# State-space loop: the skip term as a diagonal matmul, the gate on VectorE from PSUM, and four shared products a block

## The diff under test

`SHARED` gets four steps in place of three. ScalarE makes a diagonal matrix of `D_param` for each block by scaling the identity (two buffers). TensorE begins each block's sum with this matrix times `u`, two f32 matmuls of 512 columns, and the identity matmuls all accumulate behind it. VectorE's instruction in the next block's third step now multiplies the finished PSUM sum by silu(z) in place of adding the skip term, and GpSimd's gate is gone. The next block's sum waits for this gated product. At the end of the last block two instructions per half become one.

```diff
-SHARED = (4, 9, 14)
+SHARED = (4, 8, 11, 14)
...
# GpSimd
-            def gate(k):
-                pool.wait_ge(sem("m_yd"), k + 1)
-                pool.wait_ge(sem("m_zs"), k + 1)
-                pool.tensor_tensor(m_u[:, k, :], m_u[:, k, :], m_zs, ALU.mult).then_inc(sem("m_yg"), 1)
...
-                if n == 4 and k >= 1:
-                    gate(k - 1)
...
# ScalarE
+            def skip_weights(k):
+                if k >= 2:
+                    act.wait_ge(sem("m_y"), DST * (k - 2) + 1)
+                act.activation(m_skip[:, k % 2, :], ident[:, :], ACT.Copy, scale=mpar[:, k, 5:6])\
+                    .then_inc(sem("m_skip"), 1)
+
+            skip_weights(0)
             for u in range(NK * DST):
                 k, n = u // DST, u % DST
+                if n == 10 and k < NK - 1:
+                    skip_weights(k + 1)
...
# TensorE
             def add_state(u):
                 k, n = u // DST, u % DST
+                if n == 0:
+                    pe.wait_ge(sem("m_u"), k + 1)
+                    pe.wait_ge(sem("m_skip"), k + 1)
+                    if k >= 1:
+                        pe.wait_ge(sem("m_yg"), k)
+                    for c in range(2):
+                        pe.matmul(ps[:, 4 + c, :], m_skip[:, k % 2, :], m_u[:, k, c * HALF:c * HALF + HALF],
+                                  start=True, stop=False)
                 pe.wait_ge(sem("m_hc"), u + 1)
-                if u == 0:
-                    pe.wait_ge(sem("m_u"), 1)
-                elif n == 0:
-                    pe.wait_ge(sem("m_yd"), k)
                 for c in range(2):
                     last = pe.matmul(ps[:, 4 + c, :], ident[:, :], m_hc[u % 3][:, c * HALF:c * HALF + HALF],
-                                     start=(n == 0), stop=(n == DST - 1))
+                                     start=False, stop=(n == DST - 1))
                 last.then_inc(sem("m_y"), 1)
...
# VectorE
-            def skip(k):
+            def gated(k):
                 dve.wait_ge(sem("m_y"), DST * (k + 1))
-                dve.scalar_tensor_tensor(out=m_u[:, k, :], in0=m_u[:, k, :], scalar=mpar[:, k, 5:6], in1=pair(4),
-                                         op0=ALU.mult, op1=ALU.add).then_inc(sem("m_yd"), 1)
+                dve.wait_ge(sem("m_zs"), k + 1)
+                dve.tensor_tensor(m_u[:, k, :], pair(4), m_zs, ALU.mult).then_inc(sem("m_yg"), 1)
...
                 if n == 2 and k:
-                    skip(k - 1)
+                    gated(k - 1)
...
             for c in range(2):
                 dve.wait_ge(sem("m_y_last"), c + 1)
-                after(dve.scalar_tensor_tensor(out=m_u[:, k, cs[c]], in0=m_u[:, k, cs[c]], scalar=mpar[:, k, 5:6],
-                                               in1=ps[:, 4 + c, :], op0=ALU.mult, op1=ALU.add))
-                dve.tensor_tensor(m_u[:, k, cs[c]], m_u[:, k, cs[c]], m_zs[:, cs[c]], ALU.mult)\
+                dve.tensor_tensor(m_u[:, k, cs[c]], ps[:, 4 + c, :], m_zs[:, cs[c]], ALU.mult)\
                     .then_inc(sem("m_yg_last"), 1)
```

More of the change, by code:

```diff
@@ L93, in program @@
         qb_half = sb("qb_half", [128, 2, 2])
+        m_skip = sb("m_skip", [128, 2, 128])
         a_log = sb("a_log", [128, NK, DST])
```

## What the kernel has to compute

```python
x = repeat(x); x = silu(conv1d(x) + conv_b)            # u: 512 channels x 1024 tokens
delta = softplus(dtl @ W_dt.T + 2 * b_dt)
# per token t, channel d and state n (16 states):
state = exp(delta * A[:, n]) * state + (delta * u) * B_t[n]
y     = sum over n of state * C_t[n]
y     = y + u * D_param                                # the skip term
y     = y * silu(z)                                    # the gate
return y @ W_out.T
```

## Where the time went without the edit

| what | value |
|---|---|
| median of 3 runs | 981.67 us (979.06 to 982.18) |
| the profiled execution: time, span | 984.25 us, 982.5 us |
| the four loop blocks begin at (product delta*u, L1562) | 38.48, 96.25, 158.89, 220.91 us |
| PE busy over the whole span | 854.3 us (87%) |
| DVE busy | 577.1 us (59%) |
| ACT busy | 441.6 us (45%) |
| POOL busy | 280.0 us (28%) |

### One profiled run, no edit

One profiled execution on the slowest core, in us unless ns is written; L12 is line 12 of the kernel. 1 busy time (PEld: TensorE's weight loads), 2 busy tenths in 40 slices (PEclk: granted clock), 3 DMA queues, 4 the chain that ended last, 5 costly groups with the idle time before them and its releaser, 6 DMA issues.

```text
span 982.5 us, 12423 instructions
## 1 busy us (share of the span) xinstructions
PE 854.3 (87%) x5114; PEld 517.2 (53%) x5114; DVE 577.1 (59%) x706; ACT 441.6 (45%) x653; POOL 280.0 (28%) x128
## 2 busy tenths in 40 slices
PE   6688796886988899999999999998998889998665
PEld 3233332332454466666667666665884656666423
DVE  3799899899980333334225545448854443346674
ACT  3864565644416655555552212225553222222476
POOL 0189798898830000000000000001059920000000
PEclk9899899898999999999999999999699999999789
DMA  8566766569934000000000510030000000000001
GB/s 316 155 169 174 192 160 163 150 173 236 244 95 172 0 1 1 1 1 1 1 1 1 222 73 0 1 129 3 3 2 1 1 2 1 1 1 1 1 6 37
DMA packets 20264, 70.94 MB, mean 72 GB/s; under 512 B 3216, under 2 KB 4880, under 8 KB 18960
## 3 DMA queue, kind: packets, MB, share of 16 engines
q1 hardware_dynamic: 20208, 70.16, 24.3%
HBM read 66.34 MB, written 3.41 MB: 71 GB/s over the span
## 4 chain that ended last, share of the span: by engine, by line
PE 58%; DVE 11%; ACT 11%; DMA 7%; POOL 6%; issue 6%; SPq 0%; POOLq 0%; DVEq 0%; ACTq 0%
PE ps L1056 11%; PE ps L1144 11%; PE ps L1219 6%; PE ps L1203 5%; DMA region_b<-m_rows 4%; PE ps L1103 3%; POOL region_c L407 3%; PE ps L1125 3%; DMA region_c<-m_rows 3%; ACT region_c L652 2%; PE ps L1061 2%; DVE region_c L1574 2%; POOL region_b L407 2%; PE ps L897 2%; DVE ps L1569 2%
## 5 line engine op out<-in xcount | busy, mean ns | idle before, releaser
L1144 PE MATMUL ps<-region_c 128*128 128x256 f32 x512 | 122.0, 386 | 2.3 <-ACT region_c L652 2.3
L1144 PEld LDWEIGHTS ps<-region_c 128*128 128x128 f32 x512 | 99.2, 194 | 39.3 <-issue 24.5
L407 POOL TENSOR_TENSOR region_c<-region_c,region_b 128x1024 f32<-128x1024 f32 x42 | 102.9, 2457 | 56.7 <-DVE region_c L1574 52.5
L424 POOL TENSOR_TENSOR x<-x,region_a 128x2048 f32<-128x2048 f32 x1 | 4.5, 4526 | 384.7 <-DVE xn L1483 384.7
L945 PE MATMUL ps<-region_c,ident 128*128 128x512 f32 x168 | 88.1, 652 | 16.4 <-DVE region_c L1548 8.2
L1574 DVE TENSOR_TENSOR_SCAN region_c<-region_c,ps 128x1024 f32<-128x1024 f32 x43 | 97.8, 2282 | 1.2
L1651 DVE COPY region_b<-ps 128x512 f32<-128x512 f32 x32 | 21.3, 688 | 98.8 <-PE ps L1114 98.8
L1569 DVE TENSOR_TENSOR ps<-ps,region_c 128x1024 f32<-128x1024 f32 x52 | 63.1, 1214 | 7.4 <-PE ps L933 7.2
L1056 PE MATMUL ps<-xnT,region_c 128*128 128x512 f32 x128 | 62.7, 620 | 4.0 <-ACT region_c L652 4.0
L652 ACT ACTIVATE region_c<-ps 128x512 f32<-128x512 f32 x64 | 34.1, 597 | 66.1 <-PE ps L1125 66.1
L1056 PE MATMUL ps<-xnT,region_a 128*128 128x512 f32 x128 | 62.4, 610 | 0.8 <-ACT region_c L624 0.8
(11 more groups left out here) (224 smaller groups left out, 1576.4 us busy)
## 6 DMA issues: line engine op xcount, KB each, us to landing
region_b<-m_rows SPq DMA_DIRECT2D x43, 512.0 KB, 4.9
region_c<-m_rows SPq DMA_DIRECT2D x21, 512.0 KB, 4.7
xn<-m_brows SPq DMA_DIRECT2D x12, 512.0 KB, 4.3
region_a<-in_x_wo SPq DMA_DIRECT2D x2, 2048.0 KB, 12.8
m_rows<-region_b SPq DMA_DIRECT2D x4, 512.0 KB, 5.3
region_a<-in_x_wq SPq DMA_DIRECT2D x8, 256.0 KB, 7.4
region_b<-in_f_fc SPq DMA_DIRECT2D x1, 2048.0 KB, 8.3
region_b<-in_f_proj SPq DMA_DIRECT2D x1, 2048.0 KB, 12.9
```

Source lines behind the costliest of these rows:

```text
L407: pool.tensor_tensor(m_hc[u % 3], m_h[u % 3], m_cb[u % 3], ALU.mult).then_inc(sem("m_hc"), 1)
L1144: last = pe.matmul(tiles2(2 * (it // 4) + t // 2)[:, t % 2, :], o_T[:, a, 128 * t:128 * t + 128], wvo[:, 4 * (it % 4) + a, :], start=(it % ...
```

## On the chip

Change in run time: +0.84%.

| kernel | median, us | ratio to before, 95% interval |
|---|---|---|
| before | 981.92 (979.06 to 983.64) | 1 |
| changed | 990.69 (989.55 to 993.93) | 1.0084 [1.0059, 1.011] |

A forecast was written before the change was run, and what follows sets the result against it. VectorE was taken to set the loop's pace, held up by TensorE and GpSimd at fixed places. Block terms of +2.4, +2.5, +2.6 and +0.7 us, less 1 at the end, gave +7 us: 988.5 us, range 983.5 to 993.

The forecast's parts named there:

- The step on the queue behind the gate: TensorE behind its wait for VectorE: skip matmuls take the slow first place, queue grows about 1.9 us in last three blocks.
- The step on GpSimd's order: GpSimd ahead of the select: two products before the softplus step, where one lay; select starts at 207.5 against 204.7 us.
- The block sums: Loop's four blocks: +2.4, +2.5, +2.6 us for the three with a select, +0.7 for the last; 8.2 us together.
- The rival: Loop: GpSimd catches up, added matmuls fit in TensorE's wait, VectorE savings count nearly whole; 976 us, chance of faster 0.08.
- the 4.9 and 1 us of saved VectorE work: VectorE: one product of about 1.23 us removed per block, 4.9 in four; one instruction per half at loop's end, about 1.

## Looking back

### Why the prediction came true, and where its steps were off

The prediction was 988.5 us, slower, in a range of 983.5 to 993. The kernel takes 990.69 us against 981.92. The two costs that it named are both found, in the places that it named; but the sum for the blocks came so near in part by luck, since it was too high for the first two blocks and too low for the fourth.

**Main cause.** Each block's sum on TensorE may begin only when VectorE has read the old one. In the changed kernel two f32 matmuls for the skip term stand right behind that wait. TensorE has then been idle for 4.05 us, its granted clock is 0.50, and in the third block the pair takes 3.75 us; the first states and then the row of B that VectorE needs for the sixth step queue behind them. With the same matmuls issued ahead of the eighth state, and the same work on every engine, the kernel took 983.73 us, 7.0 us less and level with the kernel before (ratio 1.001 [0.9991, 1.003]). With three products on GpSimd the same move was worth 6.8 us by the medians (987.28 to 980.47 us, on two chips) and 0.83% by the ratios to the kernel before. VectorE's waits ahead of its products fell by 5.1 us with the move (12.3 to 7.2), and the span by 5.1 us. A second, smaller cost is the place of the four products on GpSimd: with the skip matmuls late, the kernel with products at steps 4, 8, 11 and 14 took 983.73 us, and with three products at steps 4, 9 and 14 it took 980.47 us.

**The step on the queue behind the gate** said that it would grow by 1.9 us in each of the last three blocks, the warm time of the pair, since the slow first place was taken over from the first state. It held in kind. VectorE's wait grew by 1.56 us in the third block (2.67 to 4.23) and by 1.95 in the fourth (0.66 to 2.61), but only by 0.51 in the second (3.27 to 3.78). The second and the fourth block, first before and then in the changed kernel:

```profile
118.91 1.23 DVE L1569 TENSOR_TENSOR ps<-ps,region_c 128x1024 f32<-128x1024 f32 x1 [3.27 <-PE ps L933]
...
240.97 1.23 DVE L1569 TENSOR_TENSOR ps<-ps,region_c 128x1024 f32<-128x1024 f32 x1 [0.66 <-PE ps L933]
```

```profile
120.03 1.23 DVE L1576 TENSOR_TENSOR ps<-ps,region_c 128x1024 f32<-128x1024 f32 x1 [3.78 <-PE ps L936]
...
247.74 1.23 DVE L1576 TENSOR_TENSOR ps<-ps,region_c 128x1024 f32<-128x1024 f32 x1 [2.61 <-PE ps L936]
```

In the second block TensorE's instructions were short again sooner after the wait than before: the first two groups of four took 3.48 and 2.10 us, against 3.75 and 3.04. Again before and then changed:

```profile
110.14 3.75 PE L945 MATMUL ps<-region_c,ident 128*128 128x512 f32 x4 [4.10 <-DVE region_c L1548]
113.68 3.04 PE L945 MATMUL ps<-region_b,ident 128*128 128x512 f32 x4
```

```profile
110.75 3.48 PE L948 MATMUL ps<-region_c,m_skip 128*128 128x512 f32 x4 [4.05 <-DVE region_c L1556]
114.02 2.10 PE L952 MATMUL ps<-region_c,ident 128*128 128x512 f32 x4
```

The first block, which waits for no gate, was given nothing by this step and still stood 0.59 and 0.31 us for rows from TensorE, where it had stood for none.

**The step on GpSimd's order** said that nine instructions in a row would end at 207.5 us on the clock of the kernel before, and that the select of the third block would start there. In the changed kernel they ran from 188.33 to 209.54 us, with one gap of 0.32 us, and the select started at 209.67. The block began 2.24 us later than before, so on the clock of the kernel before the select started at 207.43. The saved product ahead of it saved nothing, as was said. The kernel before with only four products in place of three, at steps 4, 8, 11 and 14, took 1.0049 [1.0024, 1.0073] of its time: the saving of the fourth product is lost with nothing else changed. How much of the 0.49% is the order is open, since 4.6 us of the traced execution are one select that took 8.01 us.

**The block sums** were +2.4, +2.5, +2.6 and +0.7 us, less 1 us at the end. Measured in the traces: +1.53, +1.57, +2.65 and +2.16, and -1.28 at the end. Three terms were mis-sized. In the first block GpSimd had waited 2.99 us for a DMA ahead of the softplus, and in the changed kernel it waited only 1.57 us at that place, so part of the added product fell into time that had been idle:

```profile
61.45 2.37 POOL L407 TENSOR_TENSOR region_b<-region_c 128x1024 f32<-128x1024 f32 x1 [2.99 <-DMA region_b<-m_rows]
```

```profile
59.45 2.36 POOL L403 TENSOR_TENSOR region_b<-region_c 128x1024 f32<-128x1024 f32 x1 [1.57 <-DVE region_c L1581]
```

In the second block the queue behind the gate grew by 0.51 us and not by 1.9, as told above. The fourth block was sized without ScalarE's order. Its copy of GpSimd's product for step 8 stands behind silu(z), a table load and the next decay:

```profile
257.20 1.02 ACT L584 ACTIVATE region_c<-ps 128x1024 f32<-128x1024 f32 x1 [9.59 <-PE ps L900]
258.24 1.28 ACT L460 ACT_TABLE_LOAD   x1
259.53 1.14 ACT L553 ACTIVATE region_a<-region_c,a_log 128x1008 f32<-128x1008 f32 x1
260.57 1.01 ACT L559 ACTIVATE ps<-xn 128x1024 f32<-128x1024 f32 x1
```

The scan waited 3.43 us for it, where it waited 1.45 us at this place with three products, with the skip matmuls early or late. With the products moved to steps 4, 7, 9 and 14 it was 1.89 us.

**The rival**, that GpSimd catches up, the matmuls fit in, and the 4.9 and 1 us of saved VectorE work count, failed in both halves. Only the 1 us at the end came (1.28 in the traces). The saved products never counted, not even with the skip matmuls late and the products at steps 4, 7, 9 and 14: with the skip matmuls late the kernel took 980.88 us with these four products and 980.47 with three, although VectorE has 4.4 us less to do with four. VectorE is busy most of the loop but not its only bound. From the first half of the third block to some 4 us into the fourth GpSimd runs, without a gap, for 34.48 us before and 34.47 us after, and TensorE holds VectorE up in the first half of the blocks; what VectorE saves inside such stretches it waits. Columns as in a table by stretch: stretch, length, GpSimd's busy time, clock, DMA; the kernel before and then the changed one:

```profile
190.76:225.24 34.48, 34.48 (x15) 0.95 0.65 171
```

```profile
195.65:230.12 34.47, 34.47 (x14) 0.95 0.66 172
```

What stays open: the medians differ by 8.8 us and the traces by 5.3, and the traces of single executions cannot say where the other 3.5 us lie; in the profiled pair the stretches ahead of the loop and behind it were 0.86 and 0.47 us shorter in the changed kernel, not longer. How the fourth product would do with ScalarE's copies ordered otherwise was not tried.

### What to carry to other kernels

Work that only has to happen somewhere in an accumulation should not be put first in it when its start is a wait that others queue behind: the same two matmuls of each block cost 5 to 8 us in front, and the kernel that had them in the middle and three products on GpSimd was no slower than the kernel without them (0.9981 [0.9964, 0.9999] of its time). Before work is moved off the busiest engine, look for stretches in which another engine runs without a gap to something that the busiest one waits for; there the saving turns into a wait, and the order of work on the other engine matters more than its sum. When a product is handed over through a third engine, look up what stands ahead of it in that engine's order: here the last block's copy stood behind silu(z), and the scan waited 3.43 us.

### What the runs showed of the hardware

VectorE's select and its product delta*u, which read two SBUF tensors, look as if they took turns with GpSimd's instructions, whole instructions at a time. The product delta*u takes 1.23 us ahead of the loop's first scan and 2.10 us at the start of the second block. The select takes 1.37 us before the loop, with GpSimd idle, and 3.42 us inside it, and a GpSimd instruction that starts in it takes 3.47 us in place of 2.35 (changed kernel):

```profile
34.19 1.37 DVE L1543 COPY_PREDICATED region_a<-region_a,region_c 128x1024 f32<-128x1024 uint32 x1
...
80.78 3.42 DVE L1551 COPY_PREDICATED region_a<-region_a,region_b 128x1024 f32<-128x1024 uint32 x1 [1.36 <-POOL region_b L388]
```

```profile
80.60 2.35 POOL L403 TENSOR_TENSOR region_c<-region_c,region_b 128x1024 f32<-128x1024 f32 x1
82.91 3.47 POOL L403 TENSOR_TENSOR region_b<-region_c 128x1024 f32<-128x1024 f32 x1
```

In the kernel before with four products a block on GpSimd, one select took 8.01 us. VectorE and then GpSimd in that stretch:

```profile
80.84 8.01 DVE L1544 COPY_PREDICATED region_a<-region_a,region_b 128x1024 f32<-128x1024 uint32 x1 [1.37 <-POOL region_b L387]
...
88.74 1.25 DVE L1569 TENSOR_TENSOR ps<-ps,region_c 128x1024 f32<-128x1024 f32 x1
```

```profile
80.65 2.37 POOL L407 TENSOR_TENSOR region_c<-region_c,region_b 128x1024 f32<-128x1024 f32 x1
82.95 2.37 POOL L407 TENSOR_TENSOR region_b<-region_c 128x1024 f32<-128x1024 f32 x1
85.26 2.39 POOL L412 TENSOR_TENSOR xn<-xn,region_c 128x1024 f32<-128x1024 f32 x1
```

Three GpSimd instructions in a row end at 87.65 us, and the select ends 1.2 us later, close to the 1.33 to 1.37 us that it takes alone. GpSimd then stood idle until 92.38 us. In the usual case the select waits for one such instruction. The Trainium skill says of these two engines (Trainium Architecture — The Big Picture, section "What this means for kernel authors") that their shared SBUF ports are held by "an exclusive lock (not a bandwidth split)"; the trace agrees with that, and shows besides that the select can be passed over more than once. It cost 4.6 us in this execution. Whether it makes the slower runs of this kernel (up to 991.76 us) stays open, and so it does for the kernel with the skip matmuls late and products at steps 4, 7, 9 and 14, three runs of which took 987.35 to 987.64 us and the others 979.69 to 981.53.
